# Value rows loaded as whole samples, and one weight moved to an earlier block

### What does this kernel compute?

```python
x = x + _L0_xattn_ref(_layernorm(x), ctx, ...)      # char2sub and sub2char, mixed by a gate
x = x + _L0_ffn_ref(_layernorm(x), ...)             # 8 experts, top 2, and a shared one
x = x + _L1_xattn_ref(ctx, ctx, _layernorm(x), wi, mask)
x = x + _L1_ffn_ref(_layernorm(x), ...)

# in _L0_xattn_ref
scores = einsum('bqh,bkh->bqk', Q_char, K_sub) * scale
char2sub = einsum('bqk,bkh->bqh', softmax(scores), V_sub)      # V_sub = ctx @ Wv_s.T + bv_s
sub2char = einsum('bqk,bkh->bqh', softmax(scores2), V_char)    # then interpolated to 56 rows
gate = sigmoid(concat([char2sub, sub2char]) @ Wg.T + bg)
return gate * char2sub + (1 - gate) * sub2char
```

### Which lines change?

The value rows come as one transfer a sample, of 128 partitions of 6 KB that run three partitions into the next sample (the surplus is not read); the last sample comes as 112 partitions and a rest of 13. Before, a pair came as 112 partitions in three pieces of 2 KB a partition, with a rest of 13 partitions ahead of them. Each third of a pair's sum in layer 0 now awaits both samples of the pair, in place of its own piece. `WvsT` moves from `third_w` to `second_w`, and with it the wait of `c2s`; the wait for `third_w` is put at its first readers, `lg` on TensorE and `softmax` on VectorE. Order of loads and steps is as before.

```diff
 SECOND = dict(WqsT=D, WkcT=D, Wvc=D, Wvs=D, WgaT=D, WgbT=D, bv_s_cols=D, bv_c_cols=D, bv_c_row=D, bg_row=D,
-              bv_s_row=D, w_interp=2 * PAIRS, WvcT=D)
-THIRD = dict(WvsT=D, wi=D, wiT=D, router=2 * E + 1, gate_bias=E, least_lead=E * E)
+              bv_s_row=D, w_interp=2 * PAIRS, WvsT=D, WvcT=D)
+THIRD = dict(wi=D, wiT=D, router=2 * E + 1, gate_bias=E, least_lead=E * E)
...
-        rows_dram = d["ctx"].rearrange("(p h) (r j) e -> p r h (j e)", h=2, j=BLOCKS)
+        rows_dram = d["ctx"].rearrange("s (r j) e -> (s r) (j e)", j=BLOCKS)
...
-            def load_rows(s):
-
-                dst = rows[:, s].rearrange("p h j e -> p h (j e)")
-                sp.dma_start(dst[MAIN:BR], rows_dram[s][MAIN:BR]).then_inc(rest_loaded[s], 16)
-                for c in range(3):
-                    some = slice(4 * D * c, 4 * D * (c + 1))
-                    sp.dma_start(dst[0:MAIN, :, some], rows_dram[s][0:MAIN, :, some]).then_inc(rows_loaded[s][c], 16)
+            def load_rows(s, h):
+                first = (2 * s + h) * BR
+                n = 128 if first + 128 <= SAMPLES * BR else MAIN
+                sp.dma_start(rows[0:n, s, h].rearrange("p j e -> p (j e)"),
+                             rows_dram[first:first + n]).then_inc(rows_loaded[s][h], 16)
+
+            def load_rest():
+                sp.dma_start(rows[MAIN:BR, PAIRS - 1, 1].rearrange("p j e -> p (j e)"),
+                             rows_dram[SAMPLES * BR - BR + MAIN:SAMPLES * BR]).then_inc(rest_loaded, 16)
...
-            load_rows(0)
-            load_rows(1)
+            load_rows(0, 0)
+            load_rows(0, 1)
+            load_rest()
+            load_rows(1, 0)
+            load_rows(1, 1)
...
             def chunk_of_sum(layer, s, c):
                 if layer == 0:
-                    if c == 0:
-                        pe.wait_ge(rest_loaded[s], 16)
-                    pe.wait_ge(rows_loaded[s][c], 16)
+                    for h in range(2):
+                        pe.wait_ge(rows_loaded[s][h], 16)
+                    if s == PAIRS - 1:
+                        pe.wait_ge(rest_loaded, 16)
...
                 elif kind == "c2s":
                     s, = at
-                    pe.wait_ge(third_in, 16)
+                    pe.wait_ge(second_in, 16)
...
                 elif kind == "lg":
+                    pe.wait_ge(third_in, 16)
...
                     dve.wait_ge(lg_exp, due("lg", *at))
+                    dve.wait_ge(third_in, 16)
```

More of the change, by code:

```diff
@@ L326, in build @@
         cols_loaded = [[sem(f"cols_loaded{s}{c}") for c in range(3)] for s in range(PAIRS)]
-        rows_loaded = [[sem(f"rows_loaded{s}{c}") for c in range(3)] for s in range(PAIRS)]
-        rest_loaded = [sem(f"rest_loaded{s}") for s in range(PAIRS)]
+        rows_loaded = [[sem(f"rows_loaded{s}{h}") for h in range(2)] for s in range(PAIRS)]
+        rest_loaded = sem("rest_loaded")
         stored = sem("stored")
@@ L393, in load_cols @@
                              cols_dram[s][:, :, c * CHUNK:(c + 1) * CHUNK]).then_inc(cols_loaded[s][c], 16)
-            def load_rows(s):
-                dst = rows[:, s].rearrange("p h j e -> p h (j e)")
-                sp.dma_start(dst[MAIN:BR], rows_dram[s][MAIN:BR]).then_inc(rest_loaded[s], 16)
-                for c in range(3):
-                    some = slice(4 * D * c, 4 * D * (c + 1))
-                    sp.dma_start(dst[0:MAIN, :, some], rows_dram[s][0:MAIN, :, some]).then_inc(rows_loaded[s][c], 16)
+            def load_rows(s, h):
[6 more added lines that the diff above has]
+                             rows_dram[SAMPLES * BR - BR + MAIN:SAMPLES * BR]).then_inc(rest_loaded, 16)
             sp.dma_start(first_w[:, :], d["first_w"]).then_inc(first_in, 16)
             sp.dma_start(selT[:, :], d["selT"]).then_inc(sel_loaded, 16)
-            for c in range(3):
-                load_cols(0, c)
+            load_cols(0, 0)
+            load_cols(0, 1)
+            load_cols(0, 2)
             sp.dma_start(mask_u8[:, :], d["mask"]).then_inc(mask_in, 16)
-            for c in range(3):
-                load_cols(1, c)
-            load_rows(0)
-            load_rows(1)
+            load_cols(1, 0)
+            load_cols(1, 1)
+            load_cols(1, 2)
+            load_rows(0, 0)
[3 more added lines that the diff above has]
+            load_rows(1, 1)
             sp.dma_start(third_w[:, :], d["third_w"]).then_inc(third_in, 16)
```

### What did one profiled run look like?

How to read it: one execution, slowest core, us unless ns; L and a number is a source line. 1 busy time by engine, 2 the same in 40 slices (tenths; PEclk the granted TensorE clock), 3 DMA queues, 4 the chain that set the end, 5 groups by cost and what they waited for, 6 DMA issues and landing times.

```text
span 107.0 us, 1879 instructions; the slowest of 8 cores (102.5 to 107.0 us)
## 1 busy us (share of the span) xinstructions
PE 90.4 (84%) x634; PEld 73.0 (68%) x634; DVE 55.5 (52%) x207; ACT 38.2 (36%) x102; POOL 12.1 (11%) x31
## 2 busy tenths in 40 slices
PE   6963999998990399849999988899996989999991
PEld 6951694455780298739979963339983978899980
DVE  0320126999551061387757274748155688946411
ACT  3020202757931000335443210576810348355210
POOL 6020002000000020020020132000002200064300
PEclk9995569999999755997699999999999999999999
DMA  2989999999999999998100000000000000000001
GB/s 43 236 265 294 287 299 307 195 227 232 159 234 250 408 402 301 279 256 252 54 0 0 6 3 0 0 0 0 6 3 0 0 0 0 6 0 0 0 0 49
DMA packets 5142, 13.52 MB, mean 126 GB/s; under 512 B 442, under 2 KB 2746, under 8 KB 4878
## 3 DMA queue, kind: packets, MB, share of 16 engines
q1 hardware_dynamic: 4846, 12.50, 42.7%
q10 hardware_dynamic: 288, 0.92, 3.7%
HBM read 13.28 MB, written 0.13 MB: 125 GB/s over the span
## 4 chain that ended last, share of the span: by engine, by line
PE 46%; DMA 17%; SPq 16%; DVE 13%; issue 4%; POOL 2%; ACT 0%; DVEq 0%
DMA third_w<-in_third_w 17%; PE ps L505 13%; PE ps L527 9%; PE ps L494 9%; SPq L401 6%; PE ps L477 5%; SPq L398 5%; PE ps L463 4%; SPq L392 4%; PE ps L469 3%; PE ps L656 2%; POOL rstd L439 2%; DVE hu L993 2%; DVE stats L782 1%; DVE sg L991 1%
## 5 line engine op out<-in xcount | busy, mean ns | idle before, releaser
L505 PE MATMUL ps<-xnT,up 128*128 128x112 f32 (+2 forms) x136 | 23.8, 325 | 0.1
L505 PEld LDWEIGHTS ps<-xnT,up 128*128 128x128 f32 (+1 forms) x136 | 21.3, 203 | 0.6 <-issue 0.2
L494 PE MATMUL ps<-rows,pT 125*64 125x128 f32 x192 | 14.4, 313 | 0.0
L494 PEld LDWEIGHTS ps<-rows,pT 125*64 125x64 f32 x192 | 12.7, 160 | 0.8 <-issue 0.2
L993 DVE SCALAR_TENSOR_TENSOR hu<-sg,ps 128x112 f32<-128x112 f32 (+2 forms) x34 | 10.1, 314 | 4.6 <-ACT sg L732 4.3
L477 PE MATMUL ps<-cols,qk 128*64 128x500 f32 x48 | 11.4, 595 | 0.8 <-DVE qk L1025 0.8
L527 PE MATMUL ps<-hu,down 128*128 128x112 f32 (+2 forms) x64 | 11.3, 318 | 0.2 <-DVE hu L993 0.2
L732 ACT ACTIVATE sg<-ps 128x224 f32<-128x224 f32 (+2 forms) x25 | 7.6, 316 | 10.1 <-PE ps L505 9.2
L527 PEld LDWEIGHTS ps<-hu,down 128*128 128x128 f32 (+1 forms) x64 | 9.8, 191 | 0.4 <-DVE hu L993 0.4
L439 POOL TENSOR_TENSOR rstd<-var,minus_half 128x1 f32<-128x1 f32 (+1 forms) x7 | 4.0, 571 | 51.2 <-DVE var L787 51.2
L681 ACT COPY xnT<-ps 128x128 f32<-128x128 f32 (+1 forms) x7 | 2.0, 280 | 21.2 <-PE ps L463 21.0
(11 more groups left out here) (138 smaller groups left out, 113.9 us busy)
## 6 DMA issues: line engine op xcount, KB each, us to landing
cols<-in_ctxT SPq DMA_DIRECT2D x6, 500.0 KB, 12.5
rows<-in_ctx SPq DMA_DIRECT2D x6, 448.0 KB, 17.3
up<-in_up SPq DMA_DIRECT2D x1, 1760.0 KB, 26.0
up<-in_up SPq DMA_DIRECT2D x1, 1280.0 KB, 20.2
down<-in_down SPq DMA_DIRECT2D x1, 896.0 KB, 27.1
second_w<-in_second_w ACTq DMA_DIRECT2D x1, 770.0 KB, 8.5
down<-in_down SPq DMA_DIRECT2D x1, 640.0 KB, 21.0
spread<-in_spread SPq DMA_DIRECT2D x1, 336.0 KB, 26.2
```

The source lines that it names most:

```text
L494: mm = pe.matmul(bank[HALF * half:HALF * half + HALF, :], pT[0:BR, s, j, HALF * half:HALF * half + HALF], rows[0:BR, s, half, j, :], start ...
L505: mm = pe.matmul(ring(name)[0:M, part * n:part * n + n], up[layer][:, part, t * 128:t * 128 + M], xs, start=True, stop=True)
```

### How long did it take before?

| | before |
|---|---|
| time, median of 3 runs | 107.84 us (107.44 to 108.61) |
| span of the profiled execution, slowest core (core 7) | 107.0 us |
| spans of the 8 cores, 0 to 7 | 105.9, 102.5, 105.1, 103.3, 104.3, 104.8, 102.9, 107.0 us |
| mean granted clock of TensorE, cores 0 to 7 | 0.936, 0.948, 0.933, 0.967, 0.933, 0.951, 0.965, 0.920 |
| TensorE busy, core 7 | 90.4 us, 84% |
| VectorE, ScalarE, GpSimd busy, core 7 | 55.5, 38.2, 12.1 us |
| moved by DMA, core 7 | 13.52 MB, mean 126 GB/s |

### What happened to the run time?

The kernel now needs 5.1% less time.

| | before | after |
|---|---|---|
| time, median | 108.22 us (107.44 to 108.62, 4 runs) | 102.5 us (102.33 to 102.78, 4 runs) |
| ratio after to before | | 0.9486 (0.943 to 0.9542) |
| span of the profiled execution, slowest core (core 7 in both) | 107.0 us | 100.7 us |
| spans of the 8 cores | 102.5 to 107.0 us | 97.8 to 100.7 us |
| mean granted clock, cores 0 to 7 | 0.936, 0.948, 0.933, 0.967, 0.933, 0.951, 0.965, 0.920 | 0.982, 0.983, 0.949, 0.949, 0.962, 0.983, 0.975, 0.942 |

What follows compares the result with a forecast made beforehand. TensorE was taken to set the end on every core, standing still for the third_w load at the change. Sum: 107.8 - 1.5 (earlier start) - 1.7 (clock) - 0.8 (faster rows) = 103.8 us, range 101.6 to 106.6.

Steps and rivals of the forecast that it cites:

- The wait that bounds the stage: Ahead of core 7's second attention sum: the c2s product waits 4.46 us for third_w, and the change removes this wait.
- The clock: The 48 matmuls of the second attention sum: up to 2.5 us back if the clock stays up; 1.7 us booked.
- The arrival of the rows: Pair 1's value rows land by 35.4 us; second sum starts at about 35.0 or earlier, not 37.4; 1.5 us booked.
- faster rows: Value-row loads: may move faster than 199 to 209 GB/s; about 1 us counted, 0.8 us in the sum.
- Core 1, given as the slow cores' opposite: Core 1 waited 0.15 us, its 48 matmuls took 2.84 us; it would gain less than the slow cores' 2.0 to 4.5.
- The reason given for the faster rows: Value-row loads: the same bytes in 6 KB runs instead of 2 KB pieces may move faster; about 1 us.
- The first sum's wait: First attention sum needs both samples whole, at 27 to 29 us; 1 to 3 us wait, mostly falling into idle time.
- The larger `second_w`: 64 KB more in second_w delay the early products by some 0.3 us, absorbed in idle time ahead of the second sum.
- The way to the other side: First sum waits over 3 us, clock falls, work between the sums at half speed: 109.5 us; slower given 0.06.

### Why was the prediction right, and where it was wrong?

It forecast 103.8 us (range 101.6 to 106.6) from 107.8; measured were 102.5 us from 108.2.

- **The wait that bounds the stage: right.** It said that TensorE stands still for `third_w` ahead of the second attention sum (4.46 us on core 7), and that this wait would go. It went; the small product with the value weights (c2s) runs at 32.56 us with no idle time before it.
- **The clock: right in kind, larger on the slow core.** It booked 1.7 us for the 48 matmuls of that sum running at full clock. On core 7 the granted clock went from 0.50 to 1.00 and the 48 matmuls from 5.39 to 2.84 us, 2.55 us; on core 1, whose clock was back at 1.00 by then, they took 2.84 us in both. The Trainium skill, in "TensorE: Matmul & The Clock Gate", Part 1, says that the idle engine is gated to 1.2 GHz and runs at 2.4 GHz when busy; the two levels in these rows agree.
- **The arrival of the rows: the step that was mis-sized.** It put the landing of the last rows at 35.4 us at the latest and the start of the second sum at about 35.0, 2.4 us earlier than before; of this it booked 1.5 us, without a reason for the rest, and 0.8 for faster rows, 2.3 in all. The rows landed by 31.9 us, and the sum started 4.49 us earlier on core 7. With the clock's 2.55 us in place of 1.7 this is why the measured time is lower than the forecast: it booked 4.0 us for what gave 6.63 up to the feed-forward block, 6.3 in the span of core 7 and 5.7 in the median. It also took the last piece's landing for what holds the sum back in any case. With the weight moved but the rows and the waits for single thirds left as they were, the sum started as early, at 32.98 us on the slowest core. The landing binds only because the change makes each third wait for both samples.
- **Core 1, given as the slow cores' opposite: told less than it seemed.** Its wait of 0.15 us was short because TensorE itself came late: the granted clock was 0.50 from 22 to 26 us after 1.91 us of idle time for the transposed context. It was no core without a loss.
- **The reason given for the faster rows: wrong.** It said "6 KB runs instead of 2 KB pieces". With the 2 KB pieces back but 128 partitions kept, the rows still moved at 302 to 340 GB/s and the kernel took 103.62 us. With 6 KB runs but 112 partitions they moved at 183 to 264 GB/s and it took 110.0 us. Leaving the 13-partition transfers out as well, and with them those rows of the sums, kept 212 to 267 GB/s. It is the 112-partition transfer that was slow, also where it holds a single sample: the last one of the changed kernel came at 214 to 239 GB/s. The Trainium skill advises in "SBUF — State Buffer", "The DMA setup-cost knee", to use 128 partitions and as large a single transfer as possible for DMA-bound work; these rates agree on the first half. In "DMA: Bandwidth & Descriptors", "The descriptor swizzle", it says that in a 128-partition transfer each DMA engine writes to one port of the SBUF. Whether 112 partitions lose this is shown by no run here, and why they are slow stays open.
- **The first sum's wait: too pessimistic.** It put its start at 27 to 29 us, as it now needs both samples whole; it started at 26.43 us on core 7, 0.54 us later than before. The larger `second_w` delayed its first reader by 0.08 us (9.84 to 9.92), where some 0.3 was expected.
- **The way to the other side was real, but not this kernel.** It described a first sum that waits over 3 us, a clock that falls there, work between the sums at half speed, and 109.5 us. Whole-pair waits with the slow 112-partition rows came close to it: idle of 2.62 us on the slowest core, clock 0.50 up to 36 us, and 110.0 us. The second sum started later than before, at 39.01 us, but at full clock. That kernel differs from the changed one in how the rows are loaded, so it is their rate, 298 to 356 GB/s instead of 183 to 264, that keeps the change away from it.

**The main cause** of the gain: TensorE no longer stands still for `third_w` ahead of the second attention sum (4.46 us on core 7), and that sum no longer runs at half clock (5.39 to 2.84 us). Each part of the change takes away most of this wait by itself. The larger part, as far as it was measured, is that the value rows come in transfers of 128 partitions, at 298 to 356 GB/s for all but the last sample instead of 163 to 234, so that they, and the weights queued behind them, land earlier. This part alone took the kernel to 103.26 us from 108.19, 4.9 us, with a wait of 0.65 to 1.11 us left for `third_w` and none for `up0`, the next weights in the queue. The weight move alone took it to 105.91 from 108.24, 2.3 us by the medians of all runs, beside 104.13 for the full change on the same chip; what it misses are waits of 0.18 to 1.37 us for `up0`, and on its slowest core the clock that falls with one.

Two things stay open. On the other chip the weight move alone, 102.5 to 111.98 us in four runs, was not told apart from the rows alone, 102.59 to 105.81. And the rows alone and the full change were not measured on one chip, so what the weight move adds to the rows is only told by that last wait, about a microsecond; it is not measured as a time. The full change gained 5.1% in the first measurement and 3.8%, by the medians of all runs, in the second.

### What carries over to other kernels?

Where DMA share is at 1.0, read GB/s beside it, stage by stage: a stretch with a full share and a lower rate can be a transfer of a poor shape, as here, and everything queued behind it pays. Give an uneven run of partitions a 128-partition transfer that reads over its end into the next data, if that is harmless, instead of a 112-partition one with a rest. A semaphore wait on a bigger unit of data is free only if the unit arrives in time: with the same coarser wait the kernel took 102.5 us when most rows came at 298 to 356 GB/s, and 110.0 us when they came at 183 to 264.

### What did the runs show of the hardware?

On the slowest cores, in stretches of 2 us, loads of the value rows into 112 partitions moved at 163 to 267 GB/s and those into 128 partitions at 298 to 356, at a DMA share of about 1.0 in both. The run length made no such difference: 163 to 234 with 2 KB and 183 to 264 with 6 KB into 112 partitions, 302 to 340 with 2 KB and 298 to 356 with 6 KB into 128. Both sizes divide by 16, and by the rule of the Trainium skill in "DMA: Bandwidth & Descriptors", "Why a DMA increments its semaphore by 16 and not by 1", both use 16 engines. In these rows that alone did not give the full rate.

The length of the last idle time does not alone decide whether TensorE's clock falls. Core 4 of the full change run a second time was idle for 1.35 us ahead of its first sum; the clock was 0.50 from 27 to 30 us, and its 32 matmuls took 3.13 us:

```profile
26.35 3.13 PE L505 MATMUL ps<-rows,pT 125*64 125x128 f32 x32 [1.35 <-issue]
```

Core 6 of the kernel with 112 partitions in whole 6 KB runs was idle for 2.10 us at the same step, after the same work, and kept its clock at 1.00:

```profile
27.88 1.97 PE L492 MATMUL ps<-rows,pT 125*64 125x128 f32 x32 [2.10 <-issue]
```

Before the change the eight cores waited 0.15 to 4.46 us for `third_w`. Behind waits of 2.49, 3.50, 3.92 and 4.46 us the second sum took 4.51, 4.51, 5.07 and 5.39 us; behind those of 0.15, 1.88, 1.94 and 2.25 us it took 2.84. So the clock's share of what a removed wait gives back, up to 2.55 us here, comes only on some cores, among them core 7, the slowest.
